# Layer norms between the stages of a fused attention kernel: from token layout to feature layout

**Trace summary.** How to read it: one execution, slowest core, us unless ns; L and a number is a source line. 1 busy time by engine, 2 the same in 40 slices (tenths; PEclk the granted TensorE clock), 3 DMA queues, 4 the chain that set the end, 5 groups by cost and what they waited for, 6 DMA issues and landing times.

```text
span 3471.5 us, 53873 instructions
## 1 busy us (share of the span) xinstructions
PE 3278.6 (94%) x18016; PEld 1796.7 (52%) x18016; DVE 2695.9 (78%) x6043; ACT 1684.9 (49%) x2119; POOL 2144.8 (62%) x1595
## 2 busy tenths in 40 slices
PE   5998999999999999999999999999999999999996
PEld 4774555555455455545555455555555454555542
DVE  6877888787878777786778878787778868787783
ACT  4774445444454444444454444544454444544443
POOL 3224777666667666676667656676567656676663
PEclk9999999999999999999999999999999999999998
DMA  2313222221132212221132112221222211322120
GB/s 89 95 54 104 55 55 79 73 56 46 49 92 61 50 44 68 85 61 39 43 91 64 48 43 73 82 55 43 55 69 80 48 50 46 99 65 49 46 58 19
DMA packets 334675, 215.31 MB, mean 62 GB/s; under 512 B 178808, under 2 KB 279288, under 8 KB 333368
## 3 DMA queue, kind: packets, MB, share of 16 engines
q1 hardware_dynamic: 324896, 177.27, 20.1%
q10 hardware_dynamic: 9504, 34.61, 2.5%
HBM read 173.68 MB, written 37.03 MB: 61 GB/s over the span
## 4 chain that ended last, share of the span: by engine, by line
PE 79%; DVE 13%; issue 3%; ACT 2%; POOL 2%; DMA 1%; SPq 0%; DVEq 0%; ACTq 0%; POOLq 0%
PE sc L560 25%; PE pv L574 22%; PE mxp L544 9%; PE sc L521 8%; DVE junk L990 3%; PE sc L592 3%; PE sc L582 2%; PE sc L599 2%; DVE acc L1009 1%; PE sc L606 1%; POOL acc L1134 1%; PE sc L532 1%; DVE q_lo L980 1%; DVE xtok L881 1%; PE sc L534 1%
## 5 line engine op out<-in xcount | busy, mean ns | idle before, releaser
L1134 POOL TENSOR_TENSOR acc<-acc,probs 128x512 f32<-128x512 f32 x1024 | 1421.3, 1394 | 582.6 <-ACT probs L807 474.4
L990 DVE CUSTOM_DVE_ANT_0 junk<-mxp,c_all 128x512 f32<-128x512 f32 x2048 | 1326.1, 686 | 390.6 <-PE mxp L544 386.1
L807 ACT ACTIVATE probs<-sc 128x1024 f32<-128x1024 f32 x1024 | 1050.8, 1027 | 560.2 <-PE sc L560 492.6
L574 PE MATMUL pv<-probs,v_slot 128*64 128x512 f32 x4096 | 935.4, 598 | 0.0
L1009 DVE TENSOR_TENSOR acc<-acc,probs 128x512 f32<-128x512 f32 x512 | 740.5, 1446 | 48.7 <-POOL acc L1134 8.7
L1127 POOL TENSOR_TENSOR acc<-probs 128x512 f32<-128x512 f32 x256 | 324.6, 1290 | 443.2 <-ACT probs L807 443.1
L560 PE MATMUL sc<-q_hi,k_hi 64*128 64x512 f32 x2048 | 455.2, 435 | 105.8 <-DVE k_lo L977 53.9
L574 PEld LDWEIGHTS pv<-probs,v_slot 128*64 128x64 f32 x4096 | 271.3, 136 | 502.9 <-issue 499.0
L544 PE MATMUL mxp<-k_hi,q_hi 64*128 64x512 f32 x2048 | 482.9, 465 | 1.0 <-DVE mx L990 1.0
L560 PE MATMUL sc<-q_row,k_row 64*128 64x512 f32 x2048 | 418.4, 397 | 9.1 <-DMA q_row<-m_hi 9.1
L560 PE MATMUL sc<-q_hi,k_lo 64*128 64x512 f32 x2048 | 420.1, 400 | 0.0
(11 more groups left out here) (179 smaller groups left out, 3206.7 us busy)
## 6 DMA issues: line engine op xcount, KB each, us to landing
c_all<-c_scratch SPq DMA_DIRECT2D x128, 512.0 KB, 4.1
v_scratch<-st_val ACTq DMA_DIRECT2D x64, 512.0 KB, 2.6
v_slot<-v_scratch SPq DMA_DIRECT2D x128, 256.0 KB, 3.5
rb<-reciprocal_scratch SPq DMA_DIRECT2D x128, 256.0 KB, 4.0
q_row<-m_hi SPq DMA_DIRECT2D x1024, 0.5 KB, 2.0
w_raw<-in_W_qkv SPq DMA_DIRECT2D x64, 128.0 KB, 2.8
hid<-route_scratch SPq DMA_DIRECT2D x8, 1024.0 KB, 6.8
w_raw<-in_W_r SPq DMA_DIRECT2D x64, 64.0 KB, 2.7
```

What stands on the lines that cost most here:

```text
L574: last = nc.tensor.matmul(pv[64 * h:64 * h + 64, :], v_slot[:, s, kt, 64 * h:64 * h + 64], probs[:, i, h, :], start=(kt == 0), stop=(kt == 7))
L807: nc.scalar.activation(probs[:, step % 4, :, :], sc[:, r:r + 2, :], ACT.Exp, scale=SCALE).then_inc(exp_done, 1)
L990: nc.vector.tensor_tensor_reduce(junk[:, (at + h) % 3, :], mxp[:, (at + h) % 3, :], c_all[:, h, c * HALF:(c + 1) * HALF], -1.0, 3.0e38, AL ...
L1134: nc.gpsimd.tensor_tensor(acc[:, n % 2, half, h, :], acc[:, n % 2, half, h, :], probs[:, i, h, :], ALU.add).then_inc(add_done[half][h], 1)
```

**Timings so far.**

- time, median of 3 runs: 3474.16 us (3468.22 to 3474.91)
- time of the profiled execution: 3473.68 us, span 3471.5 us
- busy: PE: 3278.6 us, 94%
- busy: DVE: 2695.9 us, 78%
- busy: ACT: 1684.9 us, 49%
- busy: POOL: 2144.8 us, 62%
- chain that ended last: PE 79%, DVE 13%, issue 3%, ACT 2%, POOL 2%

**Task.**

```python
def layer_norm(x, g, b):
    mu = jnp.mean(x, axis=-1, keepdims=True)
    var = jnp.mean((x - mu) ** 2, axis=-1, keepdims=True)
    return (x - mu) * jax.lax.rsqrt(var + 1e-05) * g + b
...
for i in range(L):                                   # L = 4
    qkv = h @ W_qkv[i]
    ...
    AC = jnp.einsum('bqhd,bkhd->bhqk', q + u, k)
    BD = jnp.einsum('bqhd,khd->bhqk', q + v, kr)
    prob = jax.nn.softmax((AC + BD) * inv_sqrt_d, axis=-1)
    vec = jnp.einsum('bhqk,bkhd->bqhd', prob, val).reshape(b, s_len, H * DH)
    h = layer_norm(h + vec @ W_o[i], ln1_g[i], ln1_b[i])
    ff = jax.nn.relu(h @ W_ff1[i] + b_ff1[i]) @ W_ff2[i] + b_ff2[i]
    h = layer_norm(ff, ln2_g[i], ln2_b[i])
```

**Change tried.** The norms between stages (28 of 512 tokens; not those of the start or of the last stage) stay in feature layout. A matmul with a constant matrix centres (`"lc"`), ScalarE copies and squares, a matmul with ones sums the squares (`"lw"`), ScalarE takes logarithm, exponential and square, GpSimd and ScalarE do one refinement of the reciprocal root, GpSimd scales, and ScalarE applies gain and bias. The steps of one norm are spread over six rounds, those of four norms start in rounds 4, 5, 14 and 15 of a stage. Scratch lies in `hid`. VectorE has no part in them. The feed-forward chunks, the split of the new hidden state (`h_high`, `h_low`, from round (5,3) to (5,1)) and the value chunks start earlier.

```diff
-POST = {(1, 1): [("t", 0), ("t", 1)], (2, 2): [("b", 0), ("b", 1)], (2, 3): [("f1", 0), ("f1", 1)], (3, 0): [("f1", 2)],
-        (3, 1): [("f1", 3), ("f1", 4), ("f1", 5)], (3, 2): [("f1", 6), ("f1", 7), ("f2", 0)], (3, 3): [("f2", 1)],
-        (4, 1): [("t", 2), ("t", 3)], (5, 2): [("b", 2), ("b", 3)]}
-VALUES = {(6, 0): (0, 1), (6, 1): (1, 4), (6, 2): (4, 7), (6, 3): (7, 9), (7, 0): (9, 10), (7, 1): (10, 13), (7, 2): (13, 16)}
+POST = {(1, 0): [("lc", 0)], (1, 1): [("lw", 0), ("lc", 1)], (1, 2): [("lw", 1)], (2, 1): [("f1", 0), ("f1", 1)],
+        (2, 2): [("f1", 2), ("f1", 3)], (2, 3): [("f1", 4), ("f1", 5)], (3, 0): [("f1", 6)], (3, 1): [("f1", 7), ("f2", 0)],
+        (3, 2): [("f2", 1), ("lc", 2)], (3, 3): [("lw", 2), ("lc", 3)], (4, 0): [("lw", 3)]}
+VALUES = {(5, 2): (0, 2), (5, 3): (2, 4), (6, 0): (4, 5), (6, 1): (5, 7), (6, 2): (7, 9), (6, 3): (9, 11), (7, 0): (11, 12),
+          (7, 1): (12, 14), (7, 2): (14, 16)}
+
+NORM_AT = [4, 5, 14, 15]
...
+        centre = lg[:, :, :].rearrange("p t e -> p (t e)")
+        n_x, n_y, n_c, n_v = (lambda half, f=f: hid[:, f, half * HALF:(half + 1) * HALF] for f in range(4))
...
+        def norm_steps(n, r, after):
+            s, at = n // PAIRS, 4 * (n % PAIRS) + r - after
+            return [4 * (s - 1) + k for k in range(4) if s and at == NORM_AT[k]]
...
+            def centred(i, dst):                                  # TensorE
+                ...
+                nc.tensor.matmul(dst, centre, hT[:, g % 2, (k % 2) * HALF:(k % 2 + 1) * HALF],
+                                 start=True, stop=True).then_inc(lc_mm, 1)
+            def squares(i, dst):
+                pe.wait_ge(lq_done, i + 1)
+                nc.tensor.matmul(dst, ones[:, :], n_y(i % 2), start=True, stop=True).then_inc(lw_mm, 1)
...
+            def centred_copy(i, src):                             # ScalarE
+                act.wait_ge(lc_mm, i + 1)
+                act.wait_ge(ln_out, 4 + i - i % 2)
+                nc.scalar.activation(n_x(i % 2), src, ACT.Copy).then_inc(lx_done, 1)
+            def centred_square(i):
+                act.wait_ge(lx_done, i + 1)
+                nc.scalar.activation(n_y(i % 2), n_x(i % 2), ACT.Square).then_inc(lq_done, 1)
+            def variance_copy(i, src):
+                act.wait_ge(lw_mm, i + 1)
+                nc.scalar.activation(n_v(i % 2), src, ACT.Identity, scale=1.0 / D, bias=eps[:, 0:1]).then_inc(lv_done, 1)
+            def first_rstd(i):
+                act.wait_ge(lv_done, i + 1)
+                nc.scalar.activation(n_c(i % 2), n_v(i % 2), ACT.Ln).then_inc(ll_done, 1)
+                act.wait_ge(ll_done, i + 1)
+                nc.scalar.activation(n_y(i % 2), n_c(i % 2), ACT.Exp, scale=-0.5).then_inc(ly_done, 1)
+                act.wait_ge(ly_done, i + 1)
+                nc.scalar.activation(n_c(i % 2), n_y(i % 2), ACT.Square).then_inc(la_done, 1)
+            def correction(i):
+                act.wait_ge(lb_done, i + 1)
+                nc.scalar.activation(n_c(i % 2), n_v(i % 2), ACT.Identity, scale=-0.5, bias=eps[:, 1:2]).then_inc(lu_done, 1)
+            def norm_finish(i):
+                act.wait_ge(lz_done, i + 1)
+                scaled(4 + i, n_x(i % 2))
...
-                    if s and (p, r) == (1, 2):
-                        ln_rsqrt(4 * s)
-                        ln_rsqrt(4 * s + 1)
-                    if s and (p, r) == (4, 2):
-                        ln_rsqrt(4 * s + 2)
-                        ln_rsqrt(4 * s + 3)
-                    if 0 < s < LAST and (p, r) == (5, 3):
+                    for i in norm_steps(n, r, 1):
+                        centred_square(i)
+                    for i in norm_steps(n, r, 2):
+                        first_rstd(i)
+                    for i in norm_steps(n, r, 4):
+                        correction(i)
+                    for i in norm_steps(n, r, 5):
+                        norm_finish(i)
+                    if 0 < s < LAST and (p, r) == (5, 1):
                         h_high(s + 1)
...
-                    if s and (p, r) in ((1, 2), (4, 2)):          # VectorE
-                        for i in range(2):
-                            ln_stats(4 * s + p // 4 * 2 + i)
-                    if s and (p, r) in ((2, 1), (5, 1)):
-                        for i in range(2):
-                            ln_norm(4 * s + p // 4 * 2 + i)
                     head0_sums(n, r)
-                    if 0 < s < LAST and (p, r) == (5, 3):
+                    if 0 < s < LAST and (p, r) == (5, 1):
                         h_low(s + 1)
...
+            def norm_check(i):                                    # GpSimd
+                half = i % 2
+                pool.wait_ge(la_done, i + 1)
+                nc.gpsimd.tensor_tensor(n_v(half), n_v(half), n_c(half), ALU.mult).then_inc(lb_done, 1)
+                nc.gpsimd.tensor_tensor(n_x(half), n_x(half), n_y(half), ALU.mult).then_inc(lp_done, 1)
+            def norm_scale(i):
+                half = i % 2
+                pool.wait_ge(lu_done, i + 1)
+                pool.wait_ge(lp_done, i + 1)
+                nc.gpsimd.tensor_tensor(n_x(half), n_x(half), n_c(half), ALU.mult).then_inc(lz_done, 1)
...
                 for r in range(4):
+                    for i in norm_steps(n, r, 3):
+                        norm_check(i)
+                    for i in norm_steps(n, r, 5):
+                        norm_scale(i)
                     if n and r == 0 and n + 1 < UNITS:
                         split_w(n + 1)
```

More of the change, by code:

```diff
@@ L61, in build @@
         r_lo = sb("r_lo", [D, SEQ], f32r)
-        ones = sb("ones", [128, 32])
+        ones = sb("ones", [128, 128])
         zeros = sb("zeros", [128, HALF])
@@ L114, in build @@
         rt3 = sb("rt3", [128, 16])
+        eps = sb("eps", [128, 2])
         flat_acc = acc[:, 0, :, :, :].rearrange("p a b n -> p (a b n)")
@@ L159, in build @@
             "ln_transposed", "ln_copied", "ln_variance", "ln_rstd", "ln_normalised", "ln_back", "ln_out"))
+        lc_mm, lx_done, lq_done, lw_mm, lv_done = (sem(s) for s in (
+            "centred", "centred_copied", "squared", "squares_summed", "variance_copied"))
+        ll_done, ly_done, la_done, lb_done, lp_done, lu_done, lz_done = (sem(s) for s in (
+            "ln_of_variance", "first_rstd", "rstd_squared", "rstd_checked", "scaled_once", "correction", "normalised"))
+        centre_done = sem("centre_ready")
         st_chain, nm_chain, act_chain = sem("stats_chain"), sem("norm_chain"), sem("act_chain")
@@ L214, in chunks_of @@
                 for kind, i in POST.get((p, r), []):
-                    extra.append((kind, {"t": H + i, "b": H + i, "f1": 8 * (s - 1) + i, "f2": 2 * (s - 1) + i}[kind]))
+                    extra.append((kind, {"lc": H + i - 4, "lw": H + i - 4, "f1": 8 * (s - 1) + i, "f2": 2 * (s - 1) + i}[kind]))
             if s < LAST and (p, r) in VALUES:
@@ L228, in freed, with order @@
         def freed(kind, i):
-            return {"sum": sum_cp, "op": op_add, "proj": lo_done, "t": ln_cp, "b": ln_out, "f1": f1_act, "f2": f2_act,
-                    "v": v_ev}[kind], i + 1
+            if kind == "t":
+                return ln_cp, order(i) + 1
+            return {"sum": sum_cp, "op": op_add, "proj": lo_done, "lc": lx_done, "lw": lv_done, "f1": f1_act, "f2": f2_act,
+                    "v": v_ev, "b": ln_out}[kind], i + 1
+        def norm_steps(n, r, after):
+            s, at = n // PAIRS, 4 * (n % PAIRS) + r - after
+            return [4 * (s - 1) + k for k in range(4) if s and at == NORM_AT[k]]
+        def order(H):
+            return H if H < 4 else H - H_END + 4
         H_END = 4 + 4 * LAST
@@ L438, in back @@
             def back(H, dst):
-                pe.wait_ge(ln_y, H + 1)
+                pe.wait_ge(ln_y, order(H) + 1)
                 for i in range(4):
@@ L581, in sums @@
                     pe.wait_ge(add_done[half][h], 7 * (n + 1))
-                    last = nc.tensor.matmul(dst[32 * g:32 * g + 32, :], ones[:, :], acc[:, n % 2, half, h, :],
+                    last = nc.tensor.matmul(dst[32 * g:32 * g + 32, :], ones[:, 0:32], acc[:, n % 2, half, h, :],
                                             start=True, stop=True, tile_position=(0, 32 * g))
@@ L616, in to_tokens @@
                 transposes(H, dst, hT[:, g % 2, (k % 2) * HALF:(k % 2 + 1) * HALF])
+            def centred(i, dst):
+                g, k = i // 4, i % 4
+                if k < 2:
+                    pe.wait_ge(op_add, 2 * PAIRS * g + 2 * PAIRS - 1 + k)
+                else:
+                    pe.wait_ge(f2_act, 2 * g + k - 1)
+                nc.tensor.matmul(dst, centre, hT[:, g % 2, (k % 2) * HALF:(k % 2 + 1) * HALF],
[3 more added lines that the diff above has]
+                nc.tensor.matmul(dst, ones[:, :], n_y(i % 2), start=True, stop=True).then_inc(lw_mm, 1)
             def end_of_round(kind, i, dst):
@@ L624, in end_of_round @@
                     out_project(i, dst)
+                elif kind == "lc":
```

(51 more changed lines are left out.)

**Effect.** New time over old: 0.9816, so faster.

The changed kernel takes 3409.61 us, median of 4 runs (3406.04 to 3410.85), against 3474.53 us before (3468.22 to 3477.61, now 4 runs): 64.9 us less, ratio 0.9816 with a 95% interval of 0.9805 to 0.9828. The profiled execution has a span of 3409.1 us.

The account below looks back on a forecast made before the run. TensorE was taken to bound the stages. Per stage, 19.4 us of norms and transposes off, 7.9 of new matmuls and 3.5 from ScalarE and GpSimd on: net 8, over seven stages 56, hence 3418 us, range 3388 to 3452.

Parts of the forecast that it names:

- slower held unlikely: Strongest way to slower: all of GpSimd's 16.7 us land on the path, 5 us lost per stage, about 3510 us; chance 0.07.
- The norms make TensorE stand for the lo half, and the lower clock afterwards is part of the price: Round with `ln_norm`: TensorE stands 3.62 us for `k_lo`, given only after the norm; 16.70 us at clock 0.80 against 10.70.
- VectorE's part: Rounds with `ln_norm` and `ln_stats`: one pair of norms costs 6.0 + 1.6 us, all of which the change takes away.
- the 6 us: Round with `ln_norm`: the norm's cost, from 16.70 us against 10.70 for the same kind of round without norm work.
- Transposes, 4.2 us per stage: Transposes of a pair of norms: 1.04 us each way, about 2.1 us per pair, taken away by the change.
- The new matmuls, 7.9 us per stage: Two added matmuls per norm, 1.98 us as in the output projection; four norms cost 7.9 us per stage, on the path.
- 3.5 us per stage come back from ScalarE and GpSimd: ScalarE's steps plus GpSimd's 16.7 us of products, delaying exponentials in (1,3), (4,2), (4,3), return about 3.5 us per stage.
- ScalarE's steps ahead of the `hi` copies may cost a microsecond: Odd rounds: ScalarE has room, 5.27 us busy in 10.70, but norm steps ahead of the `hi` copies may cost a microsecond.

**Why the prediction was right, and where it wasn't.**

The forecast was 3418 us in a range of 3388 to 3452, with slower held unlikely; 3409.6 us were measured. The main cause of the gain is that the norms' steps between stages left VectorE, where they made TensorE wait. With that arithmetic alone cut out of the old kernel, all else in place, it took 3379.9 instead of 3474.7 us; with the same instructions put back into the changed kernel, on data that nobody reads, it took 3528.2 instead of 3409.6 us. The rival, that the earlier feed-forward and value chunks brought it, falls with both.

- **The norms make TensorE stand for the lo half, and the lower clock afterwards is part of the price: right.** TensorE's waits for the lo halves (the rest of a projected query or key, which VectorE computes behind the norm) fell from 91.9 to 26.2 us. In the old kernel the 3.59 us behind such a wait of 3.30 us had a granted clock of 0.55, so mostly 1.2 GHz, the lower of its two levels, and two score passes took 0.63 us instead of 0.39; the same round of the changed kernel is at 1.00. VectorE's part was put at 7.6 us per pair, 15.2 per stage; cutting it shortened the mean stage by 13.7 (from 397.2 to 383.5 us).
- **Why VectorE is late: not seen.** The prediction took the 6 us as what norm work in VectorE's queue costs. The scaling by itself costs its rounds 0.4 to 0.5 us each. In the old kernel, four scalings take 1.12 us when GpSimd is idle and 2.03 us when one of its additions runs beside the first of them; steps on 128x4 elements take 0.16 or over 1 us. With GpSimd's additions cut in just the two scaling rounds, and VectorE's work whole, the old kernel took 3405.3 us, 67.9 us less; in a round (2,1) the pair of norms and TensorE's wait both shrank by 2.79 us. With the scaling moved behind the lo half instead, the second norm's four scalings met four GpSimd instructions, took 5.01 us, and the kernel took 3526.7 us. This is what the Trainium skill, in "SBUF — State Buffer", section "SBUF: two separate sides", states: VectorE and GpSimd share one pair of ports, and of a GpSimd instruction and a VectorE instruction in a two-port mode or with two inputs in SBUF, whichever starts first has the pair for its whole instruction while the other "fully blocks". The trace agrees: four scalings beside four GpSimd instructions of about 1.24 us each last 5.01 us, one GpSimd instruction for each scaling. So the change helps mostly because VectorE no longer has steps in rounds where GpSimd holds it up: of the 13.7 us per stage, the two scaling rounds give 9.5 back when GpSimd's additions alone are cut there (from 31.8 to 22.4 us). Why the rounds with the statistics lose their 3.2 us per stage was not tested.
- **Transposes, 4.2 us per stage: too small.** The rounds with them were 12.11 against 10.72 us and 11.49 against 10.06 of the same kind without, 1.4 us each, 5.6 per stage.
- **The new matmuls, 7.9 us per stage: a little too large.** Rounds with one of them grew by 1.08 us ((1,0), from 12.35 to 13.43), 1.01 ((4,0)) and 0.65 ((1,2), 10.71 against 10.06 without), that with two is 1.62 us longer than one without: 0.87 us each, 7.0 for eight.
- **3.5 us per stage come back from ScalarE and GpSimd, GpSimd's part where its rounds are full, (1,3), (4,2) and (4,3), through late exponentials: size near, GpSimd's place and way wrong.** With GpSimd's products cut to one column the changed kernel took 3395.0 us, so they cost 14.6 us, 2.1 per stage. But 13.2 of it lie in three rounds, (2,0) of the stages 1, 3 and 5, which fell from 16.9 to 18.2 us to 13.3. There the products stand behind the split of the value weights and ahead of the split of the next unit's weights, for which TensorE waits 2.4 us; in two of the three it then waits 2.0 us more for a lo half, and in all three a stretch at the lower clock follows (0.90 to 0.91 over the round). The rounds named stayed as they were. The step that failed is reading a round in which GpSimd is busy for 9.57 of 10.00 us as full: with the products in them those rounds are no longer than with the products cut.
- **ScalarE's steps ahead of the `hi` copies may cost a microsecond: borne out by the trace.** In round (4,1) logarithm, exponential and square stand ahead of the copy, TensorE stands 0.81 us for the lo half, and the round takes 11.48 us, against 10.72 in a stage without norms; in round (2,1) the feed-forward waits 0.5 us for ScalarE's finished norm. Together this is 1.3 us per stage, which stays when GpSimd's products are cut; with GpSimd's 2.1 it makes 3.4, against the 3.5 forecast. No run took ScalarE's steps out.

Added up with what was measured: 13.7 and 5.6 off, 7.0, 2.1 and 1.3 on, 8.9 us per stage, against 9.0 from the mean stage (397.2 to 388.2 us) and 64.9 / 7 = 9.3 over all seven. The forecast had 8.0, and some of its closeness is luck: VectorE's part was put 1.5 us too high, the transposes 1.4 too low and the new matmuls 0.9 too high. The moved chunks about cancel: the split of the hidden state lengthens round (5,1) by 0.9 us where it lengthened (5,3) by 1.45, and the value chunks, spread over more rounds, cost about 0.5 us more.

**What to carry to other kernels.**

Before work is moved off a busy engine, look whether its instructions are long by themselves or only beside another engine's: the same four instructions at 1.12, 2.03 and 5.01 us pointed at GpSimd, not at VectorE's load. An in-order engine with new work is to be searched for the round where the work lands in front of something that TensorE needs; a busy share of 96% in a round was harmless, and two products ahead of a weight split cost 3.6 to 4.9 us. Moving work to another place in the same queue can cost more than leaving it, if it meets the neighbour there.

**What the runs showed of the hardware.**

Not every VectorE instruction is held up by GpSimd. In the trace before, by tile (min/median/max in ns), the scalings spread over a factor of four, while the statistics on the same tile don't:

```profile
L862 DVE BATCH_NORM_STATS2 bst<-xtok x144: 268/276/295, 10.9 to 3462.0; 128x6 f32<-128x128 f32 x144
L881 DVE TENSOR_SCALAR xtok<-xtok,mv,rstd x144: 332/341/1456, 14.5 to 3465.0; 128x128 f32<-128x128 f32 x144
```

The statistics (L862) are no slower beside GpSimd: the 98 that start while a GpSimd instruction runs take 275 ns on average, the 46 others 280. Nor are the maxima, which read one operand from PSUM and one from SBUF (685 and 688 ns). VectorE's additions to the softmax sums, with both operands in SBUF, are: 1535 ns for the 458 that start beside GpSimd work, 688 ns for the 54 others. Their mean went from 1446 ns before to 1523 after, while GpSimd's busy time rose from 2144.8 to 2266.3 us.
